# Four strided transfers per job in place of eight, and the finishing product one step later

### What is the reference?

```python
def attn_layer(x, Wqkv, qs, ksc, Wo):
    q, k, v = jnp.split(x @ Wqkv, 3, -1)
    q, k, v = (sh(q), sh(k), sh(v))               # b, head, n, 64
    q = l2norm(q) * qs
    k = l2norm(k) * ksc
    q = q * cos * scale + rotate_half(q) * sin * scale
    inv = 1.0 / scale
    k = k * cos * inv + rotate_half(k) * sin * inv
    out = local_attention(q, k, v)                # windows of 32, keys of this window and the one before
    return out @ Wo
for i in range(DEPTH):                            # 6
    x = attn_layer(shift_tokens(x), Wqkv[i], q_scale[i], k_scale[i], Wo[i]) + x
    x = ffn_layer(shift_tokens(x), ln_g[i], ln_b[i], W1[i], b1[i], W2[i], b2[i]) + x
```

### What was edited?

Each job's QK is filled by four transfers of 64 rows, every second row of F to every second row of QK, in place of eight of 32 rows in a block. The two heads of a pair of rows now alternate in F, and the two halves of a head alternate in QK; the weights, the scales, the rotary tables and the matrix that sums squares over a head are packed in that order on the host. The finishing product of a job stands one step on, right behind the row maximum, where it stood ahead of the copy of the transposed probabilities; its transfers are taken up one step on as well, and ahead of the shift of the values on the queue.

```diff
-        perm = [sig(f"perm{j}", 128) for j in range(JOBS)]
+        perm = [sig(f"perm{j}", 64) for j in range(JOBS)]
...
+        def job_finished(n, now, nxt):
+            return (n - 4) % NS, nxt if n >= 4 else now
...
                 def permute(j, turn):
...
                     for c in range(2):
-                        for r in range(2):
-                            for half in range(2):
-                                i, to = HALF * (2 * c + r), 64 * r + HALF * half
-                                sp.dma_start(QK[to:to + HALF, side, kind, 2 * sub + c, :], F[i:i + HALF, kind, half, :]).then_inc(perm[j].sem, 16)
+                        for half in range(2):
+                            sp.dma_start(QK[bass.ds(half, 64, 2), side, kind, 2 * sub + c, :], F[bass.ds(c, 64, 2), kind, half, :]).then_inc(perm[j].sem, 16)
...
 # SyncE, step
-                    jb, tb = job_before(n, now, nxt)
+                    jf, tf = job_finished(n, now, nxt)
                     v, tv = v_unit(n, now, nxt)
+                    if tf:
+                        permute(jf, tf)
                     if v % 2 and tv:
                         shift_values(v // 4, v % 4 // 2, tv)
-                    if tb:
-                        permute(jb, tb)
...
 # VectorE, step
                     if now:
                         row_max(n, now)
+                    if tf:
+                        finish(jf, tf)
                     if prev and n == 2:
                         residual(prev)
...
                     if tj:
                         products(j, 1, tj)
-                    if tb:
-                        finish(jb, tb)
                     if now:
                         pt_copy(n, now)
...
 # GpSimd (rotate) and TensorE (scores)
-                        pool.wait_ge(*perm[j - 2].nth(128, turn))
+                        pool.wait_ge(*perm[j - 2].nth(64, turn))
-                            pe.wait_ge(*perm[j].nth(128, turn))
+                            pe.wait_ge(*perm[j].nth(64, turn))
...
 # packing on the host
-    qk = qkv[:, :, 0:2 * n].reshape(DEPTH, P, 2, JOBS // 2, 4, 2, HALF)
-    H[:, :, H_QK:H_QK + 2 * n] = qk.transpose(0, 1, 3, 2, 5, 4, 6).reshape(DEPTH, P, 2 * n)
+    qk = qkv[:, :, 0:2 * n].reshape(DEPTH, P, 2, JOBS // 2, 2, 2, 2, HALF)
+    H[:, :, H_QK:H_QK + 2 * n] = qk.transpose(0, 1, 3, 2, 6, 5, 7, 4).reshape(DEPTH, P, 2 * n)
...
-    c[:, C_HEAD:C_HEAD + P] = np.kron(np.eye(4), np.ones((HALF, HALF)))
+    c[:, C_HEAD:C_HEAD + P] = np.kron(np.eye(2), np.kron(np.ones((HALF, HALF)), np.eye(2)))
```

More of the change, by code:

```diff
@@ L1827, in pack_network @@
     H[:, :, H_V:H_V + n] = v.transpose(0, 1, 2, 4, 3, 5).reshape(DEPTH, P, n)
-    qk = qkv[:, :, 0:2 * n].reshape(DEPTH, P, 2, JOBS // 2, 4, 2, HALF)
-    H[:, :, H_QK:H_QK + 2 * n] = qk.transpose(0, 1, 3, 2, 5, 4, 6).reshape(DEPTH, P, 2 * n)
+    qk = qkv[:, :, 0:2 * n].reshape(DEPTH, P, 2, JOBS // 2, 2, 2, 2, HALF)
+    H[:, :, H_QK:H_QK + 2 * n] = qk.transpose(0, 1, 3, 2, 6, 5, 7, 4).reshape(DEPTH, P, 2 * n)
     for i, s in enumerate((a["q_scale"], a["k_scale"])):
         for half in range(2):
-            H[:, :, H_P + 2 * i + half] = np.tile(s[:, half * HALF:(half + 1) * HALF], (1, 4))
+            H[:, :, H_P + 2 * i + half] = np.tile(np.repeat(s[:, half * HALF:(half + 1) * HALF], 2, 1), (1, 2))
     wo = a["Wo"].reshape(DEPTH, PAIRS, 2, DH, P)
@@ L1860, in rotary_tables @@
     tables = np.stack([t for c, s in pairs for t in (-s, c, s)]).astype(f)
-    return np.tile(tables.transpose(2, 0, 1), (4, 1, 1))
+    return np.tile(np.repeat(tables.transpose(2, 0, 1), 2, 0), (2, 1, 1))
 def constants():
```

### Where does the old version spend its time?

One profiled execution on the slowest core, in us unless ns is written; L12 is line 12 of the kernel. 1 busy time (PEld: TensorE's weight loads), 2 busy tenths in 40 slices (PEclk: granted clock), 3 DMA queues, 4 the chain that ended last, 5 costly groups with the idle time before them and its releaser, 6 DMA issues. The chain is left out here.

```text
span 5497.7 us, 160430 instructions
## 1 busy us (share of the span) xinstructions
PE 4684.0 (85%) x63808; PEld 2744.8 (50%) x63808; DVE 3694.6 (67%) x5172; ACT 3155.3 (57%) x9549; POOL 2034.8 (37%) x1438
## 2 busy tenths in 40 slices
PE   7888888777777689989999899988998899999986
PEld 3333333322222356556666566655665566566553
DVE  5666677533333477777777777777777777777773
ACT  4444444323232367766776677666776766666774
POOL 2222222200000255554555455544555455545551
PEclk9999999877777799999999999999999999999997
DMA  1000000000000333344333433334333433343332
GB/s 45 0 0 0 0 0 0 24 0 0 0 0 0 98 87 87 84 97 94 86 86 91 97 85 87 85 92 96 86 88 93 98 84 87 90 97 86 85 85 74
DMA packets 197282, 340.10 MB, mean 62 GB/s; under 512 B 63568, under 2 KB 63568, under 8 KB 195024
## 3 DMA queue, kind: packets, MB, share of 16 engines
q1 hardware_dynamic: 196560, 330.14, 25.5%
HBM read 34.19 MB, written 6.29 MB: 7 GB/s over the span
## 5 line engine op out<-in xcount | busy, mean ns | idle before, releaser
L377 ACT ACTIVATE c_Pb<-c_S,c_nb 128x64 f32<-128x64 f32 x3072 | 918.0, 325 | 853.6 <-DVE c_nb L663 853.0
L342 POOL TENSOR_TENSOR c_F<-c_tAB 128x1024 f32<-128x1024 f32 x384 | 906.9, 2362 | 367.3 <-DMA c_QK<-c_F 213.8
L330 POOL TENSOR_TENSOR c_Pb<-c_Pb,c_rs 128x512 f32<-128x512 f32 x384 | 400.4, 1043 | 1426.0 <-DVE c_rs L671 1426.0
L644 DVE SCALAR_TENSOR_TENSOR c_tAB<-c_PA,c_WP,c_base 128x1024 f32<-128x1024 f32 x384 | 492.2, 1282 | 306.2 <-PE c_PA L450 305.9
L377 ACT ACTIVATION_READ_ACCUMULATOR c_Pb<-c_S,c_nb 128x1 f32 x3072 | 666.3, 217 | 0.0
L644 DVE SCALAR_TENSOR_TENSOR c_tAB<-c_PB,c_WP,c_base 128x1024 f32<-128x1024 f32 x384 | 491.6, 1280 | 58.8 <-PE c_PB L450 57.1
L334 POOL TENSOR_TENSOR c_sq<-c_sq 128x512 f32<-128x512 f32 x384 | 501.6, 1306 | 3.3 <-issue 2.4
L525 PE MATMUL c_S<-c_PTs,c_VE 64*64 64x32 f32 x10752 | 430.6, 222 | 62.3 <-DVE c_PTs L677 28.9
L659 DVE COPY c_VO<-c_PB 128x512 f32<-128x512 f32 x384 | 263.9, 687 | 320.4 <-PE c_PB L485 320.1
L651 DVE SCALAR_TENSOR_TENSOR c_F<-c_PD,c_F 128x1024 f32<-128x1024 f32 x384 | 466.6, 1215 | 9.0 <-ACT c_PD L368 8.8
L525 PE MATMUL c_S<-c_PTs,c_VO 64*64 64x32 f32 x13824 | 442.9, 222 | 22.8 <-issue 22.1
(11 more groups left out here) (247 smaller groups left out, 9597.9 us busy)
## 6 DMA issues: line engine op xcount, KB each, us to landing
c_QK<-c_F SPq DMA_DIRECT2D x3072, 64.0 KB, 2.0
c_VE<-c_VO SPq DMA_DIRECT2D x384, 128.0 KB
c_VE<-c_VO SPq DMA_DIRECT2D x384, 96.0 KB
c_stage<-in_w_heads SPq DMA_DIRECT2D x24, 256.0 KB, 2.9
c_WT<-in_w_tails SPq DMA_DIRECT2D x6, 1024.0 KB, 6.7
a_W<-in_w_level SPq DMA_DIRECT2D x1, 3335.5 KB, 10.7
c_WT<-in_w_tails SPq DMA_DIRECT2D x6, 537.5 KB, 4.3
b_W<-in_w_level SPq DMA_DIRECT2D x1, 3133.0 KB, 10.2
```

The source lines that it names most:

```text
L330: nc.gpsimd.tensor_tensor(p, p, rs[:, n % 2, :].unsqueeze(2).broadcast_to([P, HS, KEYS]), ALU.mult).then_inc(*p_ready.up())
L342: nc.gpsimd.tensor_tensor(F[:, j % 2], tAB[:, j % 2, 0], tAB[:, j % 2, 1], ALU.add).then_inc(*rotated.up())
L377: e = nc.scalar.activation(Pb[:, n % 2, i, :], S[:, n % 2, r, c * KEYS:(c + 1) * KEYS], ACT.Exp, bias=nb[:, n % 2, r * PS + c:r * PS + c + ...
L644: nc.vector.scalar_tensor_tensor(out=tAB[:, kind, half], in0=bank[:, :].unsqueeze(1).broadcast_to([P, 2, SEQ]), scalar=WP[:, 2 * kind + ha ...
```

### How fast was the old version?

| | before |
|---|---|
| profiled execution, time | 5499.49 us |
| its span | 5497.7 us |
| TensorE busy over the span | 4684.0 us (85%) |
| VectorE busy | 3694.6 us (67%) |
| ScalarE busy | 3155.3 us (57%) |
| GpSimd busy | 2034.8 us (37%) |
| TensorE busy, 2000 to 5400 us | 3078.93 us of 3400 |
| VectorE busy, 2000 to 5400 us | 2575.08 us of 3400 |
| granted clock, 2000 to 5400 us | 0.99 |
| transfers F to QK: count, size | 3072, 64.0 KB each |
| issue of one on the queue, median | 0.591 us |
| issue to landing, median | 2.0 us |

### What happened to the run time?

The edit hardly moved the run time (-0.4%).

The changed kernel takes 5474.46 us (median of 13 runs, 5458.2 to 5482.57) where the kernel before, run beside it, takes 5494.02 us. The ratio is 0.996, 95% interval 0.9948 to 0.9972: a gain of about 20 us, or 0.4%, where the forecast of 5500 us was a loss of 6.

A forecast was written before the change was run, and what follows sets the result against it. The prediction took the six-layer stage to be bound by TensorE's order. Savings of 80 us (65 and 15) against 92 us lost gave +12 us, about 5506 us, put slightly lower at 5500 us; range 5430 to 5560 us.

The forecast's parts named there:

- The saving on the value products: TensorE's value products waiting for the transposed probabilities' copy behind the finishing product: of 72.5 us waited, about 65 us saved.
- The saving on the scores' transfer wait: TensorE's scores waiting 39.7 us for the heads' transfer: product 2.4 us later, four issues fewer, 15 us saved.
- The product's price in its new place: On VectorE the moved product delays steps 2, 4 and 7 by 0.7, 1.1 and 0.2 us: 92 us lost.

### Why was the prediction wrong?

**The main cause of the outcome.** The gain comes from halving the number of issues on the transfer queue: with the four strided transfers alone, the product left at its old place, the kernel took 5441.14 us, 46 us below the 5487.18 us of the kernel before on the same chip. The move of the finishing product behind the next row maximum gives more than half of that back: the whole change takes 5474.46 us, 33 us more (27 us by the ratios to the kernel before). In the profiled executions the stage is 42 us longer with the move than with the transfers alone. About 21 us of that lie in the five sequences at a change of layer (82.8 against 78.5 us each) and 19 us in the 42 others; 11 of these 19 go with a lower granted clock in step 6, where the time beyond full-clock steps was 21 us with the move and 10 without, and whether the move brings that about was not tried. And the move alone, with eight transfers, took 5706.45 us, a loss of 3.7%.

**The saving on the value products: right in the wait, half in the time.** The prediction took 72.5 us of idle ahead of the value products and gave back 65. They went from 72.5 to 7.5 us. By the steps only half of it was gained: step 3 is 0.51 us shorter than with the transfers alone (7.24 against 7.75) and step 5 is 0.46 us shorter than before, while step 6 is 0.23 us longer. That is 0.74 us in 46 sequences, 34 us. Other waits of TensorE grew meanwhile, the one for the normalised probabilities from 142.9 to 178.5 us; that the rest went there is read from these sums and was not tried apart.

**The saving on the scores' transfer wait: the first of two terms that failed.** The prediction held 39.7 us of wait against a product 2.4 us later and four issues at 0.59 us fewer, called it nearly level, and counted 15 us. The wait fell to 2.9 us in the changed kernel, and with the transfers alone step 3 fell from 8.62 to 7.75 us while step 4 grew from 7.53 to 7.75: 0.65 us, or 30 us in 46 sequences. The queue's own timeline shows what was overlooked. Before, the last five of the eight issues for step 4's keys (start, length, and in the end the number of issues merged in the row; the rows of neighbouring windows overlap):

```profile
3548.99 2.15 SPq L254 DMA_DIRECT2D c_QK<-c_F  x2
3550.55 1.23 SPq L254 DMA_DIRECT2D c_QK<-c_F  x2
...
3551.82 1.22 SPq L254 DMA_DIRECT2D c_QK<-c_F  x2
3552.45 0.59 SPq L254 DMA_DIRECT2D c_QK<-c_F  x1
```

After, the first and the last of the four:

```profile
3530.85 0.51 SPq L255 DMA_DIRECT2D c_QK<-c_F  x1
...
3532.69 0.60 SPq L255 DMA_DIRECT2D c_QK<-c_F  x1
```

Before, the first of the eight started 0.18 us ahead of step 3's row maximum (3547.34) and the last 5.11 us behind it: 5.29 us for seven steps of 0.63 us and one stall, since one issue (at 3548.99) held the queue for 1.56 us. After, the first starts 1.84 us behind the row maximum and the last 3.68. The start is 2.0 us later, near the 2.4 counted, but the last issue is 1.4 us earlier. Over all sequences the medians say the same: the last issue for step 4's keys stood 5.29 us behind the row maximum before and 3.68 after. Counting issues at their median duration left out the stalls in a row of many: from 2000 us on, 421 issues of F to QK took over 0.9 us before, and 75 in the changed kernel.

**The product's price in its new place: the second and larger term that failed, and in step 7 too low.** The prediction took 0.7 us for step 2, 1.1 for step 4 and 0.2 for step 7, together 2.0 us a sequence or 92 us. Against the kernel before, these steps grew by 0.57, 0.25 and 0.47 us, 1.3 us or 59 us. Of step 4's 0.25 us, 0.22 came with the four transfers alone, so that the move cost 49 us. With the products of just these three steps put back one step earlier, the kernel took 5443.57 us and the three steps returned to 7.58, 7.53 and 11.26 us, 1.5 us a sequence or 69 us less than in the changed kernel. So the mechanism was the right one, and its price is below 92 us by each of these counts. In step 4 most of the price was offset by something else. The layer norm's scaling in that step ends on an add over a tile in SBUF, which took 1.29 us before and 0.48 us now. The timelines of VectorE and GpSimd show why, before the change and then after it:

```profile
3556.88 1.28 POOL L334 TENSOR_TENSOR c_sq<-c_sq 128x512 f32<-128x512 f32 x1
3557.16 1.29 DVE L697 TENSOR_SCALAR c_xn<-c_xn,c_WT 128x512 f32<-128x512 f32 x1
```

```profile
3537.23 1.27 POOL L335 TENSOR_TENSOR c_sq<-c_sq 128x512 f32<-128x512 f32 x1
3538.75 0.48 DVE L698 TENSOR_SCALAR c_xn<-c_xn,c_WT 128x512 f32<-128x512 f32 x1
```

Before, VectorE's add begins 0.28 us into GpSimd's add of squares and lasts until that one has ended; after, GpSimd's add is over first. The median over all 48 is 1.25 us before and 0.486 us after; with the transfers alone it is 0.94 us, and there the add begins 0.62 us into GpSimd's. The Trainium skill ("SBUF — State Buffer", section on who interferes with whom) says that VectorE's two-port modes and GpSimd share a pair of ports by an exclusive lock, so that the second one blocks until the first has finished; the trace agrees, with 0.48 us for the add alone and 1.29 us for the one that came second.

**What the sum left out.** The five sequences at a change of layer were priced as the others. They grew from 79.0 to 82.8 us on average, 19 us together; with the four transfers alone they stayed at 78.5. The growth lies in step 1 (1.0 us), step 2 (1.5), step 6 (0.7) and step 7 (1.4). At the end of steps 1, 2 and 6 VectorE has the next weights to split as well; that this leaves it no room for the product is read from its order of work and was not tried apart. In one of them TensorE, having waited 1.59 us for the gated product, also got half the clock for the next stretch (windows view of the changed kernel, start and end, length, busy times, granted clock, DMA share, GB/s):

```profile
2459.00:2462.00 3.00, 1.41 (x15) 0.71 (x10) 3.00 (x5) 2.14 (x15) 0.00 (x0) 0.97 0.01 3
2462.00:2465.00 3.00, 3.00 (x6) 1.65 (x5) 0.35 (x2) 0.83 (x4) 0.00 (x0) 0.50 0.48 175
```

At 0.50 TensorE runs at 1.2 GHz in place of 2.4, and one matmul of the projection took 0.63 us where it takes 0.39.

**The sum.** Forecast: -65 -15 +92 = +12 us, put slightly lower at 5500 us. By the medians of the steps it would be -34 for the values, -30 for the transfers, +49 for the three steps and +19 at the layer changes, +4 us. The forecast was too high by 15 us of the transfers' saving left out and by 43 us of price for steps 2, 4 and 7; the values' term, 31 us too good, and the layer changes, left out, hid 50 us of these 58. Part of why the number came as near as it did is luck. The price of the three steps alone, put right, would have turned the forecast to a gain (-65 -15 +49 = -31 us). The means say more than the medians: the 42 sequences away from a layer change went from 73.13 to 72.54 us, 25 us together, less the 19; and the stage of this pair of executions is 9 us shorter, although its steps 6 lost 21 us to a lower granted clock where those of before lost 13. The medians of 13 runs differ by 20 us. What of the remaining 11 lies in the spread of the executions (5458 to 5483 us and 5481 to 5510) and what in a cause not found stays open.

### What carries over to other kernels?

When two edits come as one, price them apart. Here the transfers are a gain of 46 us by themselves and the move is a loss in either company, of about 30 us beside four transfers and of about 220 us beside eight. A producer that moves later is paid for where its consumers sit, so follow the buffer once round: product, issues on the queue, landing, the engine that reuses the tile, and who waits for that engine. And work that fits the idle of the plain step has to be priced again in each step that carries something extra, the rare ones at a change of layer included.

### What did the runs show of the hardware?

- An issue on SyncE's queue takes a median of 0.59 us for 32 rows (64 KB) and 0.60 us for 64 rows (128 KB) of 2 KB each, and landing takes 2.0 and 2.1 us. Rows in a block and every second row are the same: 5706.45 and 5697.8 us for kernels that differ in this alone.
- In a row of issues one behind the other (four of the values' shift, then eight of the keys), one of them took 1.51 us, and the next came 1.56 us behind it. From 2000 us on, 421 of the 2949 issues of F to QK took over 0.9 us before. With four in place of eight at the old place it was 197 of 1468, and 109 of these were the last of their four. Why an issue takes so long was not tried.
- The same add on VectorE took 0.486 to 1.25 us by how it lay to GpSimd's add of 1.27 us: 1.25 us where it began 0.30 us into that one, 0.94 us at 0.62 us, and 0.486 us at 1.11 us or with GpSimd idle. At a change of layer even the copy of four columns per partition took 1.24 us three times and 2.33 us once in five, each time with GpSimd at work when it began, and 0.16 us the one time without; before the change it never met GpSimd and took 0.15 or 0.16 us all five times.
- The same step 6 took 10.73 us at a granted clock of 1.00 and 12.34 us at 0.86 within one execution, and the number of such steps differed by kernel: away from the layer changes, 31 of 42 steps 6 were below a clock of 0.98 with the products of steps 2, 4 and 7 put back, 15 in the changed kernel, 11 in the one before and 7 with the four transfers alone.
